# First sweep of a graph kernel: 17 column-sum pieces added by DMA, 24 pieces split instead of multiplied in fp32, and a doubled partial copied by ScalarE

### What is the reference?

```python
# layer 0: A' = a*adj + (1 - a)*I
out_degree = A_prime.sum(axis=1)
inv_deg = jnp.where(out_degree == 0.0, 0.0, 1.0 / out_degree)
x1 = _layernorm(x + jax.nn.relu((inv_deg[:, None] * A_prime @ x) @ W.T + b))
# layer 1: K = 5
tx_prev, tx_curr = (x1, adj @ x1)
for _ in range(2, K):
    tx_next = 2.0 * (adj @ tx_curr) - tx_prev
    tx_list.append(tx_next)
    ...
y = jnp.einsum('kni,kio,k->no', tx_stack, theta, coeff)
out = _layernorm(x1 + y)
```

### Which lines change?

`plan_pieces` takes 24 of the 72 `direct` pieces of the first sweep and marks them as split. 17 of these 24 are also `queued`: their share of the column sum comes through DMAs that GpSimd issues, from the adjacency in HBM into `col_sum` of their row, the first as a plain write, the later ones with an add; all of a row are issued right after GpSimd has halved the row two before, each waits for the one before it, and VectorE's first add of the row waits for the last. VectorE leaves their adds out; a queued piece is still loaded into its `raw` slot as well. `half_sum` has one buffer in place of two. The copies of `p_next` that only scale go from VectorE to ScalarE. The degree's inverse takes four VectorE instructions in place of six.

```diff
+QUEUED = [0, 0, 3, 3, 3, 3, 3, 2]
+MORE_SPLIT = [0, 2, 1, 1, 1, 1, 1, 0]
...
+    for g in range(NB):
+        once = [pc for pc in pieces if pc["g"] == g and pc["direct"]]
+        some = QUEUED[g] + MORE_SPLIT[g]
+        for k in range(some):
+            pc = once[len(once) * (2 * k + 1) // (2 * some)]
+            pc["direct"] = False
+            pc["queued"] = (k + 1) * QUEUED[g] // some > k * QUEUED[g] // some
...
+    in_sum, sum_first, sum_last, queued = {}, {}, {}, {g: [] for g in range(NB)}
+    adds = 0
     for h, pc in enumerate(pieces):
-        if pc["s"] == 0:
-            first = h == steps[pc["g"]]["first"]
-            in_sum[h] = h - pc["g"] + (1 if first else 0)
+        if pc["s"] == 0 and pc["queued"]:
+            queued[pc["g"]].append(pc)
+        elif pc["s"] == 0:
+            g = pc["g"]
+            late = g not in sum_first and not QUEUED[g]
+            sum_first.setdefault(g, []).append(h)
+            adds += not late
+            in_sum[h] = adds + late
+            sum_last[g] = h
+
+    queue_due = {g: sum(QUEUED[:g + 1]) for g in range(NB)}
+
+    PLAIN_PARTS = sum(1 for st in steps if st["twice"] and st["s"] <= 1)
...
# SyncE, before a raw slot is loaded again
-                    if old["s"] == 0:
+                    if old["s"] == 0 and not old["queued"]:
                         sp.wait_ge(summed, in_sum[i - RAW_SLOTS])
...
# GpSimd
+            def queue_sum(g):
+
+                for k, pc in enumerate(queued[g]):
+                    due = queue_due[g] - QUEUED[g] + k
+                    if k == 0:
+                        if g >= 2:
+                            pool.wait_ge(halved, g - 1)
+                        if due:
+                            pool.wait_ge(queue_added, 16 * due)
+                        pool.dma_start(col_sum[:, g % 2, :], a_pieces[pc["n"], pc["m"], pc["part"]]).then_inc(queue_added, 16)
+                    else:
+                        pool.wait_ge(queue_added, 16 * due)
+                        pool.dma_start(col_sum[:, g % 2, :], a_pieces[pc["n"], pc["m"], pc["part"]],
+                                       accum_op=ALU.add).then_inc(queue_added, 16)
...
-                pool.wait_ge(summed, in_sum[st["last"]])
-                if g >= 2:
-                    pool.wait_ge(deg_done, g - 1)
+                pool.wait_ge(summed, in_sum[sum_last[g]])
+                if g >= 1:
+                    pool.wait_ge(deg_done, g)
...
+                if g + 2 < NB:
+                    queue_sum(g + 2)
...
# ScalarE
+            def copy_part(g):
+
+                s, n = steps[g]["s"], steps[g]["n"]
+                act.wait_ge(piece_used, released[steps[g]["next_last"]])
+                nc.scalar.activation(vt[:, (s + 1) % 2, col(n)], p_next[part[g] % 2][:], ACT.Copy,
+                                     scale=TWICE[s + 1]).then_inc(part_copied, 1)
...
# VectorE
-                if pc["s"] == 0:
+                if pc["s"] == 0 and not pc["queued"]:
                     k = pc["g"]
-                    acc, first = col_sum[:, k % 2, :], steps[k]["first"]
-                    if i == first + 1:
+                    acc, first = col_sum[:, k % 2, :], sum_first[k][0]
+                    if QUEUED[k]:
+                        if i == first:
+                            dve.wait_ge(queue_added, 16 * queue_due[k])
+                        dve.wait_ge(summed, in_sum[i] - 1)
+                        nc.vector.tensor_tensor(acc, acc, raw[:, i % RAW_SLOTS, :], ALU.add).then_inc(summed, 1)
+                    elif i == sum_first[k][1]:
...
-                link(nc.vector.tensor_scalar(deg[:, 1, :], deg[:, 0, :], 0.0, None, ALU.is_equal))
-                link(nc.vector.tensor_tensor(deg[:, 2, :], deg[:, 0, :], deg[:, 1, :], ALU.add))
-                link(nc.vector.reciprocal(deg[:, 3, :], deg[:, 2, :]))
-                link(nc.vector.tensor_tensor(deg[:, 2, :], deg[:, 3, :], deg[:, 1, :], ALU.mult))
-                nc.vector.tensor_tensor(deg[:, 4, :], deg[:, 3, :], deg[:, 2, :], ALU.subtract).then_inc(inv_ready, 1)
+                link(nc.vector.scalar_tensor_tensor(out=deg[:, 1, :], in0=deg[:, 0, :], scalar=0.0, in1=deg[:, 0, :],
+                                                    op0=ALU.is_equal, op1=ALU.add))
+                link(nc.vector.reciprocal(deg[:, 2, :], deg[:, 1, :]))
+                nc.vector.scalar_tensor_tensor(out=deg[:, 3, :], in0=deg[:, 0, :], scalar=0.0, in1=deg[:, 2, :],
+                                               op0=ALU.not_equal, op1=ALU.mult).then_inc(inv_ready, 1)
```

More of the change, by code:

```diff
@@ L58, in plan_pieces @@
                 blocks += [(g, n, m, twice) for m in before]
-    pieces = [dict(s=steps[g]["s"], g=g, n=n, m=m, part=q, twice=twice, direct=steps[g]["s"] == 0 and not twice)
-              for g, n, m, twice in blocks for q in range(PPB)]
+    pieces = [dict(s=steps[g]["s"], g=g, n=n, m=m, part=q, twice=twice, queued=False,
+                   direct=steps[g]["s"] == 0 and not twice) for g, n, m, twice in blocks for q in range(PPB)]
+    for g in range(NB):
[5 more added lines that the diff above has]
+            pc["queued"] = (k + 1) * QUEUED[g] // some > k * QUEUED[g] // some
     count = {True: 0, False: 0}
@@ L148, in graph_layers @@
     split = [h for h, pc in enumerate(pieces) if not pc["direct"]]
-    in_sum = {}
+    in_sum, sum_first, sum_last, queued = {}, {}, {}, {g: [] for g in range(NB)}
+    adds = 0
     for h, pc in enumerate(pieces):
-        if pc["s"] == 0:
-            first = h == steps[pc["g"]]["first"]
-            in_sum[h] = h - pc["g"] + (1 if first else 0)
+        if pc["s"] == 0 and pc["queued"]:
[9 more added lines that the diff above has]
+    PLAIN_PARTS = sum(1 for st in steps if st["twice"] and st["s"] <= 1)
     FINAL = (SWEEPS - 1) * NB
@@ L181, in graph_layers @@
         col_sum = sb("col_sum", [P, 2, PW])
-        half_sum = sb("half_sum", [P, 2, BLK])
+        half_sum = sb("half_sum", [P, BLK])
         zt = sb("zt", [P, BLK])
         nat = sb("nat", [P, 2, BLK])
-        deg = sb("deg", [P, 5, MT])
+        deg = sb("deg", [P, 4, MT])
         stats = sb("stats", [P, MT, 6])
@@ L212, in graph_layers @@
         joined = sem("joined")
-        part_kept = sem("part_kept")
+        part_copied, part_taken = sem("part_copied"), sem("part_taken")
+        queue_added = sem("queue_added")
         w_done, deg_done, pre_ready, var_ready, std_ready, rstd_ready, nat_ready = (
@@ L241, in ln_index, with wait_part @@
             return g if g < NB else NB + g - FINAL
+        def wait_part(eng, q):
+            if q < PLAIN_PARTS:
+                eng.wait_ge(part_copied, q + 1)
+            else:
+                eng.wait_ge(part_taken, q + 1 - PLAIN_PARTS)
         block = ctx.enter_context(nc.Block())
@@ L282, in _ @@
             nc.gpsimd.memset(ones[:], 1.0).then_inc(consts_ready, 1)
+            def queue_sum(g):
[7 more added lines that the diff above has]
+                        pool.dma_start(col_sum[:, g % 2, :], a_pieces[pc["n"], pc["m"], pc["part"]]).then_inc(queue_added, 16)
+                    else:
+                        pool.wait_ge(queue_added, 16 * due)
+                        pool.dma_start(col_sum[:, g % 2, :], a_pieces[pc["n"], pc["m"], pc["part"]],
+                                       accum_op=ALU.add).then_inc(queue_added, 16)
             for st in steps[:NB]:
                 g = st["g"]
-                pool.wait_ge(summed, in_sum[st["last"]])
-                if g >= 2:
-                    pool.wait_ge(deg_done, g - 1)
-                nc.gpsimd.tensor_tensor(half_sum[:, g % 2, :], col_sum[:, g % 2, 0:BLK], col_sum[:, g % 2, BLK:PW],
+                pool.wait_ge(summed, in_sum[sum_last[g]])
+                if g >= 1:
+                    pool.wait_ge(deg_done, g)
+                nc.gpsimd.tensor_tensor(half_sum[:], col_sum[:, g % 2, 0:BLK], col_sum[:, g % 2, BLK:PW],
                                         ALU.add).then_inc(halved, 1)
+                if g + 2 < NB:
+                    queue_sum(g + 2)
         @block.scalar
@@ L338, in _ @@
                 if kind == "next":
+                    g = pieces[i]["g"]
+                    if i == steps[g]["next_last"] and part[g] < PLAIN_PARTS:
+                        copy_part(g)
                     continue
@@ L422, in join @@
                 elif kept in part:
-                    dve.wait_ge(part_kept, part[kept] + 1)
+                    wait_part(dve, part[kept])
                     ins = nc.vector.scalar_tensor_tensor(out=dst, in0=src, scalar=TWICE[s], in1=dst, op0=ALU.mult,
@@ L437, in keep_part @@
                 src, dst = p_next[part[g] % 2][:], vt[:, (s + 1) % 2, col(n)]
[L438 to L443, removed]
+                nc.vector.scalar_tensor_tensor(out=dst, in0=src, scalar=TWICE[s + 1], in1=dst, op0=ALU.mult,
+                                               op1=ALU.subtract).then_inc(part_taken, 1)
             def variance(q, src):
@@ L476, in layer0_rows @@
```

(10 more changed lines are left out.)

### What does the profiler show before the change?

One profiled execution on the slowest core, in us unless ns is written; L12 is line 12 of the kernel. 1 busy time (PEld: TensorE's weight loads), 2 busy tenths in 40 slices (PEclk: granted clock), 3 DMA queues, 4 the chain that ended last, 5 costly groups with the idle time before them and its releaser, 6 DMA issues.

```text
span 998.4 us, 12355 instructions
## 1 busy us (share of the span) xinstructions
PE 975.5 (98%) x4112; PEld 745.5 (75%) x4112; DVE 672.3 (67%) x828; ACT 415.5 (42%) x482; POOL 16.7 (2%) x15
## 2 busy tenths in 40 slices
PE   7999999999998999999999999999999999999997
PEld 3455667777786778888878888887788888877785
DVE  5998888899895655555466555454755555478985
ACT  1132232242353444444344444343444444457874
POOL 0000000000000000000000000000000000000000
PEclk9999999999999999999999999999999999999999
DMA  8976766655574566665666665665656665669992
GB/s 342 384 260 221 254 220 242 214 218 201 199 263 160 171 210 209 205 198 189 211 206 202 222 201 183 213 205 190 229 194 210 207 199 197 203 209 314 410 384 92
DMA packets 67069, 225.68 MB, mean 226 GB/s; under 512 B 7232, under 2 KB 11584, under 8 KB 67008
## 3 DMA queue, kind: packets, MB, share of 16 engines
q1 hardware_dynamic: 62784, 222.79, 65.5%
q10 hardware_dynamic: 4224, 2.10, 0.7%
HBM read 222.76 MB, written 2.10 MB: 225 GB/s over the span
## 4 chain that ended last, share of the span: by engine, by line
PE 92%; DVE 4%; DMA 2%; issue 1%; ACT 1%; SPq 0%; DVEq 0%; ACTq 0%
PE p_cur L589 16%; PE p_cur L591 15%; PE p_cur L590 15%; PE p_next L589 10%; PE p_next L591 10%; PE p_next L590 10%; PE p_cur L574 9%; PE p_cur L601 3%; DMA raw<-a_pieces 2%; DVE col_sum L394 2%; PE p_turn L645 2%; PE p_first L656 1%; PE p_deg L622 1%; PE p_rows L611 1%; DVE a_lo L400 0%
## 5 line engine op out<-in xcount | busy, mean ns | idle before, releaser
L400 DVE TENSOR_TENSOR a_lo<-raw,a_hi 128x1024 fp32r<-128x1024 f32 x344 | 414.7, 1225 | 233.7 <-ACT a_hi L307 227.9
L307 ACT ACTIVATE a_hi<-raw 128x1024 fp32r<-128x1024 f32 x344 | 353.7, 1055 | 332.7 <-PE p_next L591 301.5
L589 PE MATMUL p_cur<-a_hi,v_hi 128*128 128x512 f32 x688 | 284.6, 414 | 0.0
L591 PE MATMUL p_cur<-a_hi,v_lo 128*128 128x512 f32 x688 | 268.4, 390 | 0.0
L590 PE MATMUL p_cur<-a_lo,v_hi 128*128 128x512 f32 x688 | 268.1, 390 | 0.0
L589 PE MATMUL p_next<-a_hi,v_hi 128*128 128x512 f32 x448 | 186.8, 417 | 2.3 <-DVE v_lo L496 2.3
L591 PE MATMUL p_next<-a_hi,v_lo 128*128 128x512 f32 x448 | 175.1, 391 | 0.0
L590 PE MATMUL p_next<-a_lo,v_hi 128*128 128x512 f32 x448 | 174.4, 389 | 0.0
L589 PEld LDWEIGHTS p_cur<-a_hi,v_hi 128*128 128x128 f32 x688 | 129.3, 188 | 35.7 <-issue 10.6
L590 PEld LDWEIGHTS p_cur<-a_lo,v_hi 128*128 128x128 f32 x688 | 129.4, 188 | 33.9 <-issue 8.6
L591 PEld LDWEIGHTS p_cur<-a_hi,v_lo 128*128 128x128 f32 x688 | 129.1, 188 | 27.7
(11 more groups left out here) (60 smaller groups left out, 281.3 us busy)
## 6 DMA issues: line engine op xcount, KB each, us to landing
raw<-a_pieces SPq DMA_DIRECT2D x416, 512.0 KB, 4.3
yt<-x_nat SPq DMA_DIRECT2D x8, 256.0 KB, 10.7
vt<-x_t SPq DMA_DIRECT2D x8, 256.0 KB, 4.8
out<-nat ACTq DMA_DIRECT2D x8, 256.0 KB, 7.5
th<-theta SPq DMA_DIRECT2D x1, 320.0 KB, 11.5
wt<-w_t SPq DMA_DIRECT2D x1, 64.0 KB, 11.4
bb<-b SPq DMA_DIRECT2D x1, 64.0 KB, 11.3
al<-alpha SPq DMA_DIRECT2D x1, 0.5 KB, 9.5
```

The costliest lines, as they stand in the source:

```text
L307: nc.scalar.activation(a_hi[:, slot(i), :], raw[:, i % RAW_SLOTS, :], ACT.Copy).then_inc(hi_ready, 1)
L400: nc.vector.tensor_tensor(a_lo[:, slot(i), :], raw[:, i % RAW_SLOTS, :], a_hi[:, slot(i), :].bitcast(F32), ALU.subtract).then_inc(lo_ready, 1)
L589: nc.tensor.matmul(bank[:], vh, hi, start=starts and t == 0, stop=False)
L591: ins = nc.tensor.matmul(bank[:], vl, hi, start=False, stop=ends and t == PT - 1)
```

### How fast was the old version?

| | |
|---|---|
| time, median of 3 runs | 1000.23 us (998.73 to 1001.84) |
| the profiled execution | 1000.18 us, span 998.4 us |
| TensorE matmul (PE) busy | 975.5 us, 98% |
| VectorE (DVE) busy | 672.3 us, 67% |
| ScalarE (ACT) busy | 415.5 us, 42% |
| GpSimd (POOL) busy | 16.7 us, 2% |
| adjacency pieces read | 416 of 512 KB, median 4.3 us from issue to landing |
| share of PE in the chain that ended last | 92% |

### What was predicted before the run?

TensorE was taken to set the pace from row 2 on, VectorE in row 1. 24 x 0.35 = 8.4 us saved, less 2.5 to 3 us for row 1 and tight spots, gave 994.5 us, 8 in 10 between 990.5 and 1000.5.

### Did it help?

The edit hardly moved the run time (-0.45%).

The changed kernel takes 995.53 us (median of 6 runs, 994.81 to 997.32) against 999.92 us for the kernel before in the same runs: a ratio of 0.9955, 95% interval 0.9943 to 0.9968, about 4.4 us faster. Its profiled execution took 995.67 us, with a span of 993.9 us; the span before was 998.4 us.

A forecast was written before the change was run, and what follows sets the result against it.

The forecast's parts named there:

- VectorE's work fits, but narrowly: First sweep, rows 5 and 6: VectorE would have nearly 40 us of work in TensorE's 41.6 us.
- The DMAs were not seen: Later rows: 17 x 512 KB of added DMAs meet a DMA share of 0.55 to 0.6, so cost no time.
- the slower outcome: Six rows: VectorE's first add waits for three chained DMAs, 4 us a row, about 1016 us; chance of slower 0.13.
- The deduction: First sweep: 2.5 to 3 us taken off the 8.4 us gain, for row 1 and for tight spots.
- tight spots in the later rows: Rows 2 to 6: VectorE gains about 1.4 us a row, TensorE needs 1.4 us less; part of the 2.5 to 3 us.
- moving the copies and their wait off VectorE: First sweep: a copy of 0.68 us and its wait for TensorE, 8.5 us in all before, leave VectorE.

### Why was the prediction right, and which of its terms were off?

**What made the kernel faster is TensorE's cheaper pieces.** The prediction took 1.72 us for an fp32 piece and 1.37 us for a split one, 24 x 0.35 = 8.4 us in all. From the projection of row 1 to that of row 7, with 21 changed pieces between, the kernel before took 237.82 us and the changed one 230.35: 7.47 us less, where 21 x 0.35 = 7.4. The other three of the 24 come ahead of row 1's projection, where VectorE sets the time and what they save TensorE is hidden. The Trainium skill (FP8 and Floating Point Precision, TensorE Precision Notes) says that true fp32 takes four passes through the array; the trace agrees, with 0.86 us for half an fp32 piece (one 128x512 tile) against 0.23 us for one fp32r matmul of that size.

**The adding DMAs gain nothing themselves, and the split would lose without them.** With the 17 pieces added by DMA but none of the 24 split, and with the copies on ScalarE and the shorter inverse, the kernel took 998.88 us, no change from the 999.36 us before, although VectorE's work fell by 3 to 4 us in a row. With the 24 split and no DMA it took 1006.27 us, slower than before. So the prediction's reading, that TensorE sets the pace and VectorE's work fits, but narrowly, held on both sides: 11 adds more, 13.4 us at 1.22 us, and VectorE is busy for 42.55 of 43 us (186 to 229 us) where the changed kernel has 39.94. TensorE then waits for low parts, and 2.6 us are lost in that row; the larger part of the loss, 7.7 us in the next row, is a price that the prediction did not name: GpSimd's halving of the column sum took 10.13 in place of 2.21 us beside the full VectorE, TensorE waited 5.03 us for it, and ran at half the clock after the wait.

**The DMAs were not seen, as predicted.** A chain of three lands within a row (6.5 us each), VectorE never waited for it, and row 1 was as late without any of them (projection at 81.61 us) as with them (81.45 us). That also disposes of the slower outcome that the prediction named, VectorE waiting for the chain (1016 us).

**The deduction was taken in the wrong place.** The prediction took 2.5 to 3 us off, for 1.4 us of VectorE in row 1 and for tight spots in the later rows. The later rows cost nothing: TensorE has no wait there that is worth naming. Row 1 cost more: TensorE goes on after the first `v_lo` 3.64 us later than before (75.60 against 71.96 us), and the projection of row 1 starts 3.25 us later. Four low parts more, of 1.14 us each, stand on VectorE ahead of that `v_lo`, and the prediction had two of them:

- Row 1's own two cost about the 1.4 us that the prediction took: VectorE comes to row 2's first add 1.38 us later than before. With these two pieces fp32 again the wait ended at 73.98 us, 1.62 us earlier.
- Row 2's first two are the term that was missing: the prediction booked them in row 2, but VectorE works four pieces ahead, so they stand in front of row 0's `v_lo`. From row 2's first add to that `v_lo` VectorE takes 2.26 us more than before.
- With row 2's split pieces later in the row as well, only 0.95 us more came back (73.03 us). A row whose sum starts by DMA pays a whole add for its first piece, which before was half of one; in the changed kernel the add that VectorE leaves out for the queued piece makes up for it, and with that piece later in the row it does not. The 1.07 us left to 71.96 us are that add, by VectorE's timeline. It is no part of the changed kernel's loss: with all 24 split and no DMA TensorE went on at 75.58 us, with the DMAs and none of the 24 split at 71.75 us.

Each of these times is from one execution, and the projection of row 0 starts between 44.22 and 44.77 us in them, so they are good to about half a us.

The sum is then 7.47 - 3.25 = 4.2 us by the sweep's end, and 4.4 us measured. The forecast was 994.5 us, 5.7 us of gain; most of the 1.3 us between is this term. That the deduction came as near as it did is in part luck: it allowed about as much for tight spots in the later rows, where nothing was lost, as for row 1.

**Getting the time back was harder than its terms.** With row 1's pieces fp32 again TensorE went on 1.62 us earlier, but the projection came only 0.60 us earlier and the kernel took 994.76 us. The same 18 matmuls took 6.87 in place of 5.85 us, since 13 of them in place of 8 took 0.43 us each and not 0.23. The granted clock from 72 to 80 us was 0.61 and 0.54 in two windows of 4 us (the changed kernel: 0.53 and 0.61; before: 0.66 and 0.91). TensorE had idled for 4.4 us ahead of it (4.6 in the changed kernel, 2.3 before).

**One step was not settled:** that moving the copies and their wait off VectorE helps. With the copies back on VectorE the kernel took 997.14 us (ratio 0.9978, 0.9967 to 0.9989), which hints at up to 2 us, but its profiled execution matches the changed kernel's row by row.

### What carries over to other kernels?

Work taken off an engine that isn't the bottleneck was worth nothing alone here, and was what let the bottleneck's saving through: try the two halves of such a change apart before crediting either. When an engine runs ahead of the pace-setter, added work lands earlier than the row it belongs to; look for the first value that the pace-setter waits for, and count everything the helper now does in front of it. A wait that is shortened but not removed can give the time back at the lower clock.

### What did the runs show of the hardware that was not expected?

- GpSimd's add of two 128x512 fp32 halves took 1.27 us at its shortest, where VectorE had only small one-input work beside it, 2.2 us mostly, 4.48 us once in the changed kernel, and 10.13 us under an unbroken run of VectorE instructions with two SBUF inputs (with all 24 split and no DMA). There it cost TensorE a wait of 5.03 us. The Trainium skill (GPSIMD Engine Reference, Specifications) says that GpSimd shares its SBUF interfaces with VectorE and contends with VectorE's instructions of two SBUF inputs; the trace agrees, and shows that it can become a wait of TensorE.
- VectorE's add beside a halving of 2.2 us takes up to 2.32 in place of 1.22 us, before and after the change. Beside the halving of 10.13 us VectorE's adds and low parts kept their 1.22 us.
- An adding DMA of 512 KB needed 0.86 us on GpSimd to issue, a plain one 0.59 us, with VectorE nearly full (0.73 us for the first). The 17 of them, 11 adding and 6 plain, landed in 6.5 us (median), against 4.4 us for a plain piece on the other queue.
- After a wait of 3.4 to 5.0 us TensorE's matmuls ran at 0.43 us, half the clock (1.2 of 2.4 GHz), for 3.5 to 6.0 us before they were back at 0.23 us.
